# Bias products repeated on TensorE while it waits, in the exact steps and in the tail's own steps

## The chip, the cores and the metric

The kernel runs on all 8 cores of one Trainium2 chip. Each core works on 16 of the 128 sequences in full precision, and every core repeats the plain recurrence for all of them. The time is that of one execution in microseconds of the device, taken on the slowest of the eight cores. Nothing is exchanged between the cores during the run, so the time is the maximum of eight separate ones.

## What is computed

A tanh recurrence over 32 steps makes states `hs`, and a feed-forward layer with simulated quantisation is applied to them; its result is added to `x`:

```python
xw = einsum('ntd,dh->nth', x, Wx) + b
h  = tanh(xw_t + h @ Wh)                      # 32 steps, hs = all h
x  = act_qdq(hs)                              # scale = max|x| / 32767, over the whole tensor
up, gate = act_qdq(x @ Wup.T), act_qdq(x @ Wgate.T)
sig  = fixed_qdq_u16(sigmoid(gate))
gate = act_qdq(gate * sig);  o = act_qdq(gate * up)
return x_in + o @ Wdown.T
```

Each `act_qdq` needs the maximum over all 128 sequences. This is why every core computes all states, gates and ups, and keeps only its own 16 sequences for the output.

## The kernel before

**Two programs follow each other**, with a barrier of all engines between them. `exact_and_plain` runs 11 exact steps (`EXACT = 11`, t from 0 to 10). In an exact step the product of the state and Wh is summed in a fixed order of roundings: TensorE (PE) makes products that are rounded to a grid, ScalarE (ACT) copies them (L526), VectorE (DVE) forms prefix sums (L789), PE adds the low products on the same banks (L386), ACT copies those (L533) and negates the prefixes (L546), and DVE folds all into one sum (L799). DVE then computes tanh to the last bit (L823 to L902) and splits the new state (L781, L783). PE spreads the split state with 8 small products (L471), and DVE makes a diagonal form of it (L264, `h_diag`), from which PE makes the next grid products. The same is done one step ahead for x (`x_prod` in two banks, `x_links`), where ACT sums rows (`fold_x`, L557).

**The grid bias** is a product of `bias_in` (zero but for its first row) with 512 columns of ones (L372). It opens each grid product and puts a constant under it.

**Side work** is woven into the exact steps by slots: steps 0 to 2 make the plain recurrence for all sequences (L407, L408 on PE, L568 on ACT); step 3 turns the feed-forward weights; steps 4 to 7 make 48 tiles of up and gate for their maximum (L432 on PE, L590 on ACT, 12 in a step, `FIRST_TILE_STEP = 4`); steps 8 to 10 make the gate tiles again and keep them (`PEAK_STEP = 8`, L440 on PE, L598 on ACT). The tiles use two PSUM banks, so the tile after next waits until ACT has copied one. Each engine has one queue, which it works through in order, and the order of the code in each engine's block is the order of the queue.

**The tail** is the second program. Its 21 own steps (`own_step`, i from 0 to 20) finish the recurrence for the core's own sequences in plain precision: four 16-column matmuls on PE (L1159, L1160), then a tanh on ACT (L1200). Between them ACT computes sigmoids (L1205, two in each of i = 0 to 7), magnitudes (L1224, two in each of i = 0 to 3) and, from i = 8 on, copies one up tile a step (L1213), which PE made (`upper`, L1148). Seven up tiles go out early, in the steps of `EARLY_UPPER_STEPS`. `keep_clock` (L1166) repeats the bias product with 256 columns, into a bank that is not in use, 4 times in steps 0 to 3 and 5 times in step 4. DVE runs its chain of maxima beside that: `gate_sig` (L1299, L1302), `gs_integers` (L1314), `o_peak` (L1319, which waits for 8 up tiles copied by ACT), the own tokens (L1340, which waits for the last own step), and then the output. Six bias products of 512 columns (L517) stand at the end of the first program; 20, 24 and 14 of 256 columns stand near the end of the second.

Of the kernel before, what the change touches and what calls it, by code (L numbers as in the profile page):

```python
# [27 lines left out]
EXACT = 11  # L28
OWN = P // CORES
G = 4  # L30
# [27 lines left out]
def exact_and_plain(nc, inp, shared):  # L58
# [5 lines left out]
    with ExitStack() as ctx:  # L64
# [6 lines left out]
        def sem(name):  # L71
            return ctx.enter_context(nc.semaphore(name))

        X, H = 0, 1
# [5 lines left out]
        PLAIN_STEPS = -(-T // PLAIN_PER_STEP)  # L80
        TOKENS_STEP = PLAIN_STEPS
        FIRST_TILE_STEP = TOKENS_STEP + 1
# [4 lines left out]
        PEAK_STEP = FIRST_TILE_STEP + TILE_STEPS  # L87
# [51 lines left out]
        h_prod = psum("h_prod", [P, G, OWN * K])  # L139
# [15 lines left out]
        bias_in = shared["bias_in"]  # L155
# [6 lines left out]
        ones = shared["ones"]  # L162
# [54 lines left out]
        low_copied = [sem("x_low_copied"), sem("h_low_copied")]  # L217
# [54 lines left out]
        def bank_rows(b):  # L272
            return row_parts(PARTS)[b // PAIR]

# [12 lines left out]
        ROWS_BESIDE_GRID = (0, 0, 1, 2, 4)  # L287
        VECTOR_ROWS = {1: 2, 3: 3, 4: 2, 9: 3, 10: 2}
        X_ORDER = ((1, HALVES[0]), (0, HALVES[1]), (1, HALVES[1]))
        PARTS = 2  # L290
        def row_parts(n):
            return [slice(i * OWN // n, (i + 1) * OWN // n) for i in range(n)]
# [29 lines left out]
        def _(pool):  # L322
# [15 lines left out]
            def negate(c, u, i):  # L338

                pool.wait_ge(prefix_ready[c], PARTS * u + i + 1)  # L340
                rows = row_parts(PARTS)[i]
                nc.gpsimd.tensor_scalar(minus_slots(c)[:, rows, 0:P - 1], prefix_slots(c)[:, rows, 0:P - 1], -1.0, 1.0,  # L342
# [8 lines left out]
            for t in range(EXACT):  # L351
                negate(X, t, 0)
                if t == 0:
                    pool.wait_ge(x_ready, 4)
                pool.wait_ge(prefix_ready[H], PARTS * (t + 1))
                negate(X, t, 1)
# [10 lines left out]
        def _(pe):  # L367
# [22 lines left out]
            def x_grid(u, g):  # L390
                if g == 0 and u:
                    pe.wait_ge(x_diag_ready, u)

                if G * u + g >= X_BANKS:
                    pe.wait_ge(low_copied[X], G * u + g + 1 - X_BANKS)
                grid_bias(x_prod[:, g % X_BANKS, :])
                grid_products(X, x_prod[:, g % X_BANKS, :], g, u)

            def x_low(u, g):
                low_products(X, x_prod[:, g % X_BANKS, :], g, u)  # L400

            def plain(i):

                if i:
                    pe.wait_ge(plain_ready, i)
                z = side[i % SIDE_BANKS][:, 0:P]
                nc.tensor.matmul(z, wx[:, :], hs_all[:, i, :], start=True, stop=False)  # L407
                nc.tensor.matmul(z, wh[:, :], hs_all[:, i - 1, :] if i else cond_all[:, :],  # L408
                                 start=False, stop=True).then_inc(z_ready, 1)
# [55 lines left out]
            for t in range(EXACT):  # L465
                more_x = t + 1 < EXACT

                pe.wait_ge(h_split_ready, t + 1)
                for g in range(G):
                    for part in range(2):  # L470
                        last = nc.tensor.matmul(h_quarters[:, g, 0:OWN], select[:, part, g, :], h_split[:, part, :],  # L471
                                                start=(part == 0), stop=(part == 1))
                last.then_inc(quarters_ready, 1)

                for g in range(G - 1):
                    grid_bias(h_prod[:, g, :])
                if t == 0:
                    pe.wait_ge(weights_ready, 3)
                    for g in HALVES[0]:
                        x_low(0, g)  # L480
                    pe.wait_ge(x_first_diag, 2)
                    for g in HALVES[1]:
                        x_grid(0, g)
                    pe.wait_ge(whole_ready[H], 2)
                if t:
                    side_work(t, 0)
                for g in range(G):
                    pe.wait_ge(h_diag_ready if g < G // 2 else h_late_diag_ready, t + 1)
                    if g == G - 1:
                        grid_bias(h_prod[:, g, :])  # L490
                    grid_products(H, h_prod[:, g, :], g, t)
                if t == 0:
                    for g in HALVES[1]:
                        x_low(0, g)
                    pe.wait_ge(plain_loaded, 16 * 5)
                    side_work(t, 0)
                    pe.wait_ge(weights_ready, 6)
                side_work(t, GRID_SLOT)
                for g in range(G):
                    low_products(H, h_prod[:, g, :], g, t)  # L500
                if more_x:
                    for g in HALVES[0]:
                        x_grid(t + 1, g)
                slot = GRID_SLOT + 1
                side_work(t, slot)
                for part, half in X_ORDER:
                    for g in half:
                        slot += 1
                        side_work(t, slot)
                        if more_x:  # L510
                            (x_low if part else x_grid)(t + 1, g)
                for slot in range(slot + 1, SLOTS_PER_STEP):
                    side_work(t, slot)

# [5 lines left out]
        def _(act):  # L520
            def copy_grid(c, bank, g, u):
                act.wait_ge(grid_sums[c], G * u + g + 1)

                if u and g % PAIR == 0:
                    act.wait_ge(prefix_ready[c], PARTS * (u - 1) + g // PAIR + 1)
                nc.scalar.mul(bank_slots(grid_part[c], g), groups(bank), -1.0).then_inc(grid_copied[c], 1)  # L526
# [129 lines left out]
            for t in range(EXACT):  # L656
# [29 lines left out]
                if t:  # L686
                    fold_x(t, OWN // 2, OWN - VECTOR_ROWS.get(t, 0))
                for part, half in X_ORDER:
                    for g in half:
# [366 lines left out]
def feed_forward(nc, inp, shared, out):  # L1056
# [5 lines left out]
    BANKS = 7  # L1062
# [1 line left out]
    UPPERS = M * NCH  # L1064
    SIGMOID_STEPS = (M - 1) * NCH // 2
    MAGNITUDE_STEPS = NCH // 2
    EARLY_UPPER_STEPS = (0, 1, 2, 3, 5, 6, 7)
    FIRST_UPPERS = 2 * NCH + 2
    KEEP_CLOCK = [4 * (i < MAGNITUDE_STEPS) + 5 * (i not in EARLY_UPPER_STEPS) for i in range(BANKS + 1)]
    OWN_GATE_AT, OWN_UP_AT = FIRST_UPPERS, UPPERS + M  # L1070
    TILES = UPPERS + 2 * M
    HALF = CH // 2
    with ExitStack() as ctx:  # L1073
# [9 lines left out]
        bias_in, ones = shared["bias_in"], shared["ones"]  # L1083
        y = [psum(f"y{i}", [P, CH]) for i in range(BANKS)]
        z_own = psum("z_own", [P, CH])
# [56 lines left out]
        @block.tensor  # L1142
        def _(pe):
            def tile(at, weights, moving):

                if at >= BANKS:
                    pe.wait_ge(tile_copied, at - BANKS + 1)
                nc.tensor.matmul(y[at % BANKS][:, :], weights, moving, start=True, stop=True).then_inc(tile_y, 1)  # L1148

            def upper(n):  # L1150
                m, s = chunk(n)
                tile(upper_at(n), wT[:, 0, m, :], tokens[:, s])

            def own_step(i):
                t = EXACT + i

                if i:
                    pe.wait_ge(own_state, i)
                nc.tensor.matmul(z_own[:, 0:OWN], wx[:, :], xT_own[:, t, :], start=True, stop=False)  # L1159
                nc.tensor.matmul(z_own[:, 0:OWN], wh[:, :], hs_own[:, t - 1, :], start=False, stop=True) \  # L1160
                    .then_inc(own_z, 1)

            def keep_clock(n, bank):

                for _ in range(n):
                    nc.tensor.matmul(bank[:, 0:CH // 2], bias_in[:, :], ones[:, 0:CH // 2], start=True, stop=True)  # L1166

            for i in range(OWN_STEPS):
                own_step(i)
                if i < len(KEEP_CLOCK):  # L1170
                    keep_clock(KEEP_CLOCK[i], y[sum(j < i for j in EARLY_UPPER_STEPS)])
                if i in EARLY_UPPER_STEPS:
                    upper(EARLY_UPPER_STEPS.index(i))
                if SIGMOID_STEPS < i <= SIGMOID_STEPS + FIRST_UPPERS - BANKS:
                    upper(BANKS + i - SIGMOID_STEPS - 1)

            pe.wait_ge(own_tokens_ready, 1)
            for m in range(M):
                tile(OWN_GATE_AT + m, wT[:, 1, m, :], own_tokens)
            for n in range(FIRST_UPPERS, UPPERS):  # L1180
                upper(n)
            for m in range(M):
                tile(OWN_UP_AT + m, wT[:, 0, m, :], own_tokens)
            keep_clock(20, z_own)
            pe.wait_ge(own_product_ready, 1)
            keep_clock(24, z_own)
            pe.wait_ge(peak_ready, 2)
            keep_clock(14, z_own)
            for half, ready in enumerate((first_o_ready, last_o_ready)):
                pe.wait_ge(ready, 1)  # L1190
                for m in range(M):
                    last = nc.tensor.matmul(o_out[half][:, 0:HALF], wT[:, 2, m, :], own_o[:, m, halves[half]],  # L1192
                                            start=(m == 0), stop=(m == M - 1))
                last.then_inc(down_ready, 1)
# [230 lines left out]
```

## Time and profile before

| | us |
|---|---|
| median of 3 runs | 460.53 (460.48 to 461.37) |
| profiled execution | 460.92 |
| its span, from the first instruction to the last, slowest core (4) | 458.9 |
| fastest core (0) | 449.6 |
| DVE busy on core 4 | 418.9 (91%) |
| ACT busy on core 4 | 382.8 (83%) |
| PE busy on core 4 | 327.1 (71%) |

Engines: PE is TensorE's matmuls, PEld its weight loads, DVE VectorE, ACT ScalarE, POOL GpSimd. PEclk is the granted clock of TensorE as a share of 2.4 GHz. It has two levels, 1.0 (2.4 GHz) and 0.5 (1.2 GHz), and a value between them is a mean over a stretch that has both. In a timeline, the idle time of the engine ahead of an instruction and what ended it stand in brackets. Times in the trace count from the span's start. On core 4 the exact steps end at 388 to 391 us, and the rest is the tail.

### The profile page before, as it was taken

The numbers are of one execution on the slowest core, as the hardware profiler recorded it, in microseconds if no ns is written. First come the engines' busy times: TensorE is split into PE (matmuls) and PEld (weight loads), VectorE is DVE, ScalarE is ACT, GpSimd is POOL, SyncE is SP. The second block draws the span as 40 slices with busy tenths as digits, with TensorE's granted clock in tenths as the row PEclk, the third lists the DMA queues.
The fourth block names the chain that finished last, engine by engine and source line by source line (L and its number), as shares of the span: only waits on it lengthen the run. The fifth ranks groups of instructions, "written<-read, shape, count | busy, mean of one in ns | idle before, by whom it ended". The sixth has DMA issues, their size and how long they took to land. (4 is left out here: it accounts for less than half of the span.)

```text
span 458.9 us, 4655 instructions; the slowest of 8 cores (449.6 to 458.9 us)
## 1 busy us (share of the span) xinstructions
PE 327.1 (71%) x1490; PEld 239.9 (52%) x1490; DVE 418.9 (91%) x617; ACT 382.8 (83%) x752; POOL 73.5 (16%) x47
## 2 busy tenths in 40 slices
PE   2937867947854767956956966966875846789887
PEld 2926756846744543733733643653563622556556
DVE  8899999899999988699999899899989799895885
ACT  6688597797798498998997998998898999974871
POOL 0133140140113140140140140140110110000000
PEclk9988795987885597987996996996987986956998
DMA  8400000000000000000000000000000000000000
GB/s 208 145 1 1 0 1 0 1 1 1 1 0 0 0 2 1 0 0 1 0 1 0 1 0 1 2 1 0 0 2 1 0 1 0 1 0 1 0 0 23
DMA packets 1896, 4.59 MB, mean 10 GB/s; under 512 B 464, under 2 KB 1104, under 8 KB 1744
## 3 DMA queue, kind: packets, MB, share of 16 engines
q1 hardware_dynamic: 1872, 4.30, 3.4%
q8 instruction: 11, 0.18, 0.2%
q14 instruction: 13, 0.11, 0.1%
HBM read 4.04 MB, written 0.26 MB: 9 GB/s over the span
## 5 line engine op out<-in xcount | busy, mean ns | idle before, releaser
L557 ACT ACTIVATE x_links<-x_links 128x384 f32<-128x384 f32 x156 | 80.3, 551 | 0.0
L342 POOL TENSOR_SCALAR x_links<-x_links 128x1016 f32<-128x1016 f32 x22 | 34.9, 1588 | 281.8 <-DVE x_links L789 189.7
L799 DVE TENSOR_REDUCE h_sums<-h_links 128x8 f32<-128x3064 f32 x22 | 72.5, 3336 | 2.9 <-ACT h_links L546 2.8
L432 PE MATMUL side<-hs_all,wT 128*128 128x512 f32 x96 | 54.4, 681 | 26.2 <-ACT gate L590 26.2
L386 PE MATMUL x_prod<-x_diag,st_hh 128*128 128x256 f32 x88 | 39.6, 450 | 25.0 <-ACT x_grid_part L526 25.0
L789 DVE TENSOR_TENSOR_SCAN x_links<-keep,x_grid_part 128x1024 f32<-128x1024 f32 x22 | 50.3, 2286 | 1.6 <-ACT x_grid_part L526 1.6
L789 DVE TENSOR_TENSOR_SCAN h_links<-keep,h_grid_part 128x1024 f32<-128x1024 f32 x22 | 49.0, 2268 | 0.0
L533 ACT COPY x_links<-x_prod 128x512 f32<-128x512 f32 x44 | 37.8, 867 | 10.9 <-PE x_prod L386 9.9
L539 ACT ACTIVATE x_links<-x_links 128x512 int8<-128x512 uint8 x22 | 42.7, 1943 | 0.4
L372 PE MATMUL x_prod<-ones,bias_in 128*128 128x512 f32 x44 | 26.3, 597 | 21.7 <-DVE st_all L770 8.7
L590 ACT ACTIVATE gate<-side,scale 128x512 f32<-128x512 f32 x48 | 32.6, 697 | 9.5 <-PE side L432 9.2
L440 PE MATMUL side<-hs_all,wT 128*128 128x512 f32 x48 | 28.3, 713 | 16.8 <-ACT gate L598 16.8
L386 PEld LDWEIGHTS x_prod<-x_diag,st_hh 128*128 128x128 f32 x88 | 21.2, 241 | 36.1 <-ACT x_grid_part L526 30.8
L432 PEld LDWEIGHTS side<-hs_all,wT 128*128 128x128 f32 x96 | 18.9, 215 | 39.3 <-ACT gate L590 32.0
L264 POOL TENSOR_TENSOR x_diag<-mask,x_piece 128x2048 fp32r<-128x2048 f32 x10 | 36.4, 3645 | 7.1 <-issue 7.1
L546 ACT ACTIVATE h_links<-h_links 128x1016 f32<-128x1016 f32 x22 | 35.9, 1630 | 0.0
L557 ACT ACTIVATION_READ_ACCUMULATOR x_links<-x_links 128x1 f32 x156 | 35.6, 228 | 0.0
L264 DVE TENSOR_TENSOR h_diag<-mask,h_prod 128x1024 fp32r<-128x1024 f32 x22 | 25.8, 1213 | 10.4 <-PE h_prod L471 10.4
L533 ACT COPY h_links<-h_prod 128x512 f32<-128x512 f32 x44 | 34.6, 885 | 0.3 <-PE h_prod L386 0.3
L526 ACT ACTIVATE h_grid_part<-h_prod 128x512 f32<-128x512 f32 x44 | 25.2, 600 | 9.4 <-PE h_prod L379 9.4
L407 PE MATMUL side<-hs_all,wx 128*128 128x128 f32 x64 | 16.6, 347 | 22.2 <-ACT hs_all L568 22.2
L1148 PE MATMUL y<-hs_all,wT 128*128 128x512 f32 x48 | 30.7, 744 | 0.0
(197 smaller groups left out, 945.8 us busy)
## 6 DMA issues: line engine op xcount, KB each, us to landing
hs_all<-in_xT_all SPq DMA_DIRECT2D x1, 2048.0 KB, 12.3
gate<-in_w_ffn SPq DMA_DIRECT2D x1, 576.0 KB, 13.7
gate<-in_x_rep SPq DMA_DIRECT2D x1, 352.0 KB, 3.4
gate<-in_wx_rep SPq DMA_DIRECT2D x1, 256.0 KB, 3.6
gate<-in_wh_rep SPq DMA_DIRECT2D x1, 256.0 KB, 5.9
xT_own<-in_xT_own SPq DMA_DIRECT2D x1, 256.0 KB, 13.8
out<-o_sum SPq DMA_DIRECT2D x2, 128.0 KB, 1.7
wx<-in_wx SPq DMA_DIRECT2D x1, 64.0 KB, 3.6
```

The source lines that it names most:

```text
L264: return engine.tensor_tensor(diagonal(c, u)[:, :, rows, :], mask[:, :].unsqueeze(1).unsqueeze(1).broadcast_to(shape), quarters.unsqueeze( ...
L342: nc.gpsimd.tensor_scalar(minus_slots(c)[:, rows, 0:P - 1], prefix_slots(c)[:, rows, 0:P - 1], -1.0, 1.0, ALU.mult, ALU.mult).then_inc(neg ...
L386: last = nc.tensor.matmul(out[:, s], st[c][:, g, :], diagonals(c, u, g, b), start=False, stop=(st is st_ll), skip_group_check=True)
L432: nc.tensor.matmul(side[n % SIDE_BANKS][:, :], wT[:, j, m, :], token_chunk(c), start=True, stop=True).then_inc(y_ready, 1)
L533: nc.scalar.copy(bank_slots(low_slots(c), g), groups(bank)).then_inc(low_copied[c], 1)
L539: nc.scalar.activation(x_last_bytes(I8)[:, rows, late_links], x_last_bytes(U8)[:, rows, late_links], ACT.Copy, scale=-128.0).then_inc(x_ma ...
L546: nc.scalar.mul(minus_slots(c)[:, rows, 0:P - 1], prefix_slots(c)[:, rows, 0:P - 1], -1.0) \
L557: nc.scalar.activation(row, row, ACT.Copy, accum_out=xw[:, u, n:n + 1]).then_inc(x_rows_summed, 1)
L590: nc.scalar.activation(y_stage[:, i, :], side[n % SIDE_BANKS][:, :], ACT.Abs, scale=scale[:, HS:HS + 1]) \
L789: v.tensor_tensor_scan(links[c][:, rows, :].rearrange("p n (k a) -> p (n k) a", a=3)[:, :, 1], keep[:, :, :].rearrange("p n k -> p (n k)") ...
L799: return v.tensor_reduce(h_sums[:, rows], links[H][:, rows, 0:CHAIN - 1], AX.X, ALU.add)
L1148: nc.tensor.matmul(y[at % BANKS][:, :], weights, moving, start=True, stop=True).then_inc(tile_y, 1)
```

## The change

A `keep_clock(t, place)` is added to PE's queue in the exact steps. It waits until ACT has copied the last low products of the step (`low_copied[H]`), since it writes into their first bank, and then repeats the bias product with 512 columns. Place 0 stands after the two x grid products of the next step and ahead of the side work; place 1 behind the first x low products; place 2 behind the second. Counts by step: 8 at place 0 in steps 1 and 2; none in steps 0 and 3; 15 at place 1 in step 4; 9 and 18 at places 0 and 1 in steps 5 to 7; 14 and 14 at places 0 and 2 in step 8; 4 and 15 at places 0 and 1 in step 9; 24 at place 0 in step 10. In the tail's own steps the counts go from 4, 4, 4, 4, 5 to 4, 6, 6, 6, 13, 1, 1, 8, 1, the last early up tile goes from own step 7 to own step 8, and 30 products stand where 20 stood behind the last tile. No other engine gets or loses an instruction, and no DMA is touched.

```diff
+        KEEP_CLOCK = {t: (0, 0, 0) for t in range(EXACT)}
+        KEEP_CLOCK.update({t: (8, 0, 0) for t in range(1, PLAIN_STEPS)})
+        KEEP_CLOCK[FIRST_TILE_STEP] = (0, 15, 0)
+        KEEP_CLOCK.update({t: (9, 18, 0) for t in range(FIRST_TILE_STEP + 1, PEAK_STEP)})
+        KEEP_CLOCK[PEAK_STEP] = (14, 0, 14)
+        KEEP_CLOCK[PEAK_STEP + 1] = (4, 15, 0)
+        KEEP_CLOCK[PEAK_STEP + 2] = (24, 0, 0)
...
+            def keep_clock(t, place):
+
+                n = KEEP_CLOCK[t][place]
+                if n:
+                    pe.wait_ge(low_copied[H], G * (t + 1))
+                for _ in range(n):
+                    nc.tensor.matmul(h_prod[:, 0, :], bias_in[:, :], ones[:, :], start=True, stop=True)
...
                 if more_x:
                     for g in HALVES[0]:
                         x_grid(t + 1, g)
+                keep_clock(t, 0)
                 slot = GRID_SLOT + 1
                 side_work(t, slot)
-                for part, half in X_ORDER:
+                for n, (part, half) in enumerate(X_ORDER):
                     for g in half:
                         slot += 1
                         side_work(t, slot)
                         if more_x:
                             (x_low if part else x_grid)(t + 1, g)
+                        if n == 0 and g == half[0]:
+                            keep_clock(t, 1)
+                    if n == 0:
+                        keep_clock(t, 2)
...
-    EARLY_UPPER_STEPS = (0, 1, 2, 3, 5, 6, 7)
+    EARLY_UPPER_STEPS = (0, 1, 2, 3, 5, 6, 8)
     FIRST_UPPERS = 2 * NCH + 2
-    KEEP_CLOCK = [4 * (i < MAGNITUDE_STEPS) + 5 * (i not in EARLY_UPPER_STEPS) for i in range(BANKS + 1)]
+    KEEP_CLOCK = (4, 6, 6, 6, 13, 1, 1, 8, 1)
...
-            keep_clock(20, z_own)
+            keep_clock(30, z_own)
```

## Rows read from the trace of the kernel before

**Rows 1.** The page, core 4: engines' busy time; TensorE's granted clock in 40 slices.
```profile
PE 327.1 (71%) x1490; PEld 239.9 (52%) x1490; DVE 418.9 (91%) x617; ACT 382.8 (83%) x752; POOL 73.5 (16%) x47
...
PEclk9988795987885597987996996996987986956998
```
**Rows 2.** View of the cores: span and mean granted clock.
```profile
core 4: 458.9 us, clock 0.829
...
core 7: 451.5 us, clock 0.841
```
**Rows 3.** Waits of DVE on core 4: us in total, times, longest.
```profile
DVE h_diag L264 <- PE h_prod L471: 10.4, 6, 3.7
DVE x_links L1319 <- ACT up_abs L1213: 5.1, 1, 5.1
DVE h_sums L799 <- ACT h_links L546: 2.8, 3, 1.4
DVE z L823 <- ACT x_links L557: 2.3, 4, 1.3
...
DVE real L1322 <- PEq L64: 1.4, 1, 1.4
...
DVE own_tokens_int L1340 <- ACT hs_own L1200: 1.1, 1, 1.1
```
**Rows 4.** Stretches of core 4: length, busy time by engine, granted clock, DMA.
```profile
232.00:239.00 7.00, 3.19 (x14) 1.64 (x12) 7.00 (x3) 7.00 (x14) 5.17 (x2) 1.00 0.00 0
239.00:246.00 7.00, 1.86 (x2) 0.84 (x3) 7.00 (x3) 6.40 (x21) 0.00 (x0) 0.54 0.00 0
...
376.00:386.00 10.00, 3.02 (x4) 1.30 (x5) 9.56 (x21) 9.54 (x26) 0.00 (x0) 0.51 0.00 0
403.00:421.00 18.00, 17.64 (x47) 10.80 (x46) 15.41 (x12) 9.09 (x20) 0.41 (x1) 0.53 0.00 0
```
**Rows 5.** Stretches of core 7's own steps, columns as in rows 4.
```profile
402.00:406.00 4.00, 4.00 (x13) 2.36 (x11) 3.96 (x2) 3.24 (x7) 0.00 (x0) 0.57 0.00 0
406.00:423.00 17.00, 16.48 (x77) 10.48 (x76) 15.94 (x15) 11.69 (x28) 0.41 (x1) 1.00 0.00 1
```
**Rows 6.** Timeline of PE on core 4, own steps: start, length, instruction, [idle before].
```profile
400.35 0.84 PE L1166 MATMUL y<-ones,bias_in 128*128 128x256 f32 x5
402.30 0.40 PE L1159 MATMUL z_own<-xT_own,wx 128*128 128x16 f32 x2 [1.12 <-ACT hs_own L1200]
...
416.32 2.06 PE L1148 MATMUL y<-hs_all,wT 128*128 128x512 f32 x2
...
422.29 1.10 PE L1148 MATMUL y<-hs_all,wT 128*128 128x512 f32 x2
```
**Rows 7.** Timeline of DVE on core 4: starts of steps 2, 5 and 10.
```profile
87.07 1.22 DVE L264 TENSOR_TENSOR h_diag<-mask,h_prod 128x1024 fp32r<-128x1024 f32 x1 [1.63 <-PE h_prod L471]
...
189.81 2.35 DVE L264 TENSOR_TENSOR h_diag<-mask,h_prod 128x1024 fp32r<-128x1024 f32 x2 [3.70 <-PE h_prod L471]
...
363.42 2.35 DVE L264 TENSOR_TENSOR h_diag<-mask,h_prod 128x1024 fp32r<-128x1024 f32 x2 [2.53 <-PE h_prod L471]
```
**Rows 8.** Timeline of PE on core 4, step 6, and its gate tiles in step 10.
```profile
232.10 0.39 PE L379 MATMUL x_prod<-ones,bias_out 128*128 128x512 f32 x1
232.32 1.88 PE L432 MATMUL side<-hs_all,wT 128*128 128x512 f32 x4
237.04 0.39 PE L386 MATMUL x_prod<-x_diag,st_hh 128*128 128x256 f32 x1 [2.84 <-ACT x_grid_part L526]
...
244.14 3.78 PE L432 MATMUL side<-hs_all,wT 128*128 128x512 f32 x4 [6.11 <-ACT gate L590]
...
382.98 5.55 PE L440 MATMUL side<-hs_all,wT 128*128 128x512 f32 x8 [11.20 <-ACT gate L598]
```
**Rows 9.** Timeline of ACT on core 4, step 6.
```profile
233.52 1.58 ACT L533 COPY h_links<-h_prod 128x512 f32<-128x512 f32 x2
...
243.37 1.29 ACT L590 ACTIVATE gate<-side,scale 128x512 f32<-128x512 f32 x2
...
246.25 0.69 ACT L590 ACTIVATE gate<-side,scale 128x512 f32<-128x512 f32 x1 [0.85 <-PE side L432]
247.95 0.69 ACT L590 ACTIVATE gate<-side,scale 128x512 f32<-128x512 f32 x1 [1.02 <-PE side L432]
```

## The prediction, made before the changed kernel was run

> **What bounds the kernel now.** I read the page first: DVE is busy 91% of the span, ACT 83%, PE 71%, and the granted clock dips to half in most steps [rows 1]. So the change, which gives only PE more to do, can pay only where a slow PE makes DVE wait. I therefore read all waits of DVE on the slowest core, and not PE's. Two kinds hang on PE. At the start of an exact step DVE waits for the eight small products of L471, six times, 10.4 us together. In the tail `o_peak` waits 5.1 us and the own tokens 1.1 us for ACT, and ACT waits for PE there [rows 3]. Then I compared the cores, since the slowest sets the time: core 7 runs the same program in 7.4 us less than core 4 [rows 2].
>
> **Where the two cores differ.** In the own steps core 4 runs 18 us at a mean clock of 0.53, core 7 only the 4 us from 402 to 406 at 0.57 and then 17 us at 1.00 [rows 4, 5]. An up tile takes PE 2.06 us at half clock and 1.10 us at full clock [rows 6]; the own steps go by the tile, so each gets longer by about a microsecond, and ACT reaches the eighth up tile late. PE looks busy there (17.64 of 18 us), but the slow clock makes the busy time. Ahead of the fall stands the thin place: own step 4 has no up tile, five bias products (0.84 us) and then 1.12 us idle [rows 6].
>
> **Tail, part by part.** Own steps 1 to 3 get two products more each. A product of 256 columns costs (0.84 - 0.28)/4, about 0.14 us, where 0.28 is a single one's length as the same row implies, so 0.28 us a step; ACT has two sigmoids and two magnitudes to do before it asks for the next state, which covers it. Own step 4 goes from 5 to 13, 8 x 0.14 = 1.1 us, exactly the idle 1.12 us [rows 6]. Steps 5, 6 and 8 get one product, 0.14 us. In step 7 eight products (1.1 us) take the place of an up tile (1.10 us), which moves to step 8, into the wait for ACT's first copy. None of this is late for ACT at full clock; the thinnest step now has more columns than the ones through which core 7 stayed at 1.00. What goes: the 5.1 us and the 1.1 us, and a few tenths by which the last sigmoids come late, on core 4. DVE is next in line: on core 7, whose tail shows how it is without the long fall, it waits nowhere for up tiles. The 30 products for 20 stand ahead of a wait for DVE; cost nothing, or at most 10 x 0.14 = 1.4 us if that cover were gone. **Term: 6.5 us** (5.5 to 6.8).
>
> **Exact steps, where the product pays.** Step 6 is the pattern, and steps 4, 5, 7 and 9 repeat it. The clock is 1.00 from 232 to 239 and 0.54 from 239 to 246 [rows 4], after PE stood idle for 6.11 us until ACT, behind its row sums, copied a tile [rows 8]. The four matmuls of the next two tiles then take 3.78 us where the same four took 1.88 us, and ACT waits 0.85 and 1.02 us for them [rows 8, 9]. That lateness of 1.9 us runs through the alternation of PE and ACT to L471, and DVE sees it at the next step's start.
> The cost in the queue: one product of 512 columns takes 0.22 us at full clock (232.10 to 232.32, [rows 8]). Place 0 can start when the low products are copied, at 235.10 [rows 9]: 9 x 0.22 = 2.0 us, to 237.1. Queued behind it are the two tiles that used to run at 232.32 (1.88 us, to 239.0), the x low products (six of 256 columns, 6 x 0.11 = 0.7 us, to 239.7) and the 18 products of place 1 (4.0 us, to 243.7). ACT frees the tile bank at about 244.1, when PE's next tile starts [rows 8], so all of it lies in PE's idle time with 0.4 us to spare; ACT does not want the two delayed tiles before 243.37 [rows 9]. POOL and the DMA queues are not touched. Step 4 starts 15 x 0.22 = 3.3 us after the x low products into an idle time of the same kind; step 8 has 28 and step 9 has 19 in two idle times each.
>
> **What of it reaches DVE.** The six waits are 1.63 us at step 2, 3.70 at step 5, 2.53 at step 10 [rows 7], and so 10.4 - 7.9 = 2.6 us at steps 6, 7 and 8 together. With 1.9 us regained in each step the last three vanish: I take 2.4. At step 5 the gain is at most 1.9 of 3.70, since PE is still in its queue of tiles when the state comes: I take 1.5. At step 10 likewise: 1.9 of 2.53. At step 2 I take half of 1.63, 0.8, because only 8 products (1.8 us) stand in the idle time of step 1 and the plain recurrence behind them is thin. Sum 6.6 us. DVE's waits for ACT (2.8 and 2.3 us, [rows 3]) have their largest part in step 4, behind step 3, which gets nothing; step 9's share, up to 1.4 us for the fold and something for z, is ACT being late from step 8: I take 1.2. The barrier wait of 1.4 us [rows 3] is ACT finishing its gate tiles after DVE; in step 10 PE idles 11.20 us and 24 products fill 5.3 of them, so the eight matmuls (5.55 us, clock 0.51, [rows 4, 8]) get only partly faster: 0.3. **Term: 8.1 us.** Both ends: 1.5 us, if the clock falls in what is left of each idle time, to 11 us.
>
> **What speaks against the full term.** In front of place 0, PE now idles from 232.4 to 235.1 us, 2.7 us, because the tiles that filled this time stand behind the wait. The nearest row is the idle time of 2.84 us at 237.04, through which core 4 kept its full clock [rows 8, 4]; but step 6 reached it after more work. Some cores will lose the clock there and run the first products at half of it. They then end about 1.7 us later, that is 245.4, 1.3 us late for ACT, against 1.9 us regained. So it costs most of one step's gain and hardly more. The slowest of eight cores is one that has less luck: I take 0.4 us off.
>
> **Sum.** 6.5 + 8.1 - 0.4 = 14.2 us. The profiled execution is 460.92 us, 2.0 us more than its span, and 0.4 us above the median of 460.53. 460.9 - 14.2 = 446.7; less a few tenths for that 0.4, the forecast is **446.5 us**. Its own range, from the ends above, is 442 to 451.
>
> **A rule to weigh.** The own steps and the tiles run on all eight cores at once, and the rows show 1.00 on core 7 from 406 to 423 [rows 5]; nothing between full and half is held in any stretch that I read. The Trainium skill (TensorE: Matmul & The Clock Gate, section Part 1: The HAM clock gate) says that a current limiter takes a die to 13/16 of the clock when three of its cores run dense matmuls, and that operands of all zeros do not trip it. By that rule, an estimate from its figure, dense stretches would take 16/13 as long, and more products would bring them on. The bias products have one row of 128 that is not zero, so it would hardly apply.
>
> **Rivals.**
> (a) *The exact steps give nothing*: the clock falls in the idle time that is left in front of place 0 and behind place 1, or another wait of DVE takes over. Then only the tail and the 1.5 us remain: 460.7 - 6.5 - 1.5 = about 453. Base of these sums is 460.7, the profiled time less the same few tenths. For it: the 2.7 us of new idle time, and step 10's rest of 11.2 - 5.3 = 5.9 us. Against it: the 2.84 us survived.
> (b) *The tail still falls on some core*: the cores pass the thin place at different moments, so that core 4 lost 18 us of full clock there and core 7 under 4 [rows 4, 5]. Then 460.7 - 8.1 + 0.4 = 453. Against it: eight products more in own step 4.
> (c) *Slower: PE's queue blocks ACT.* If the clock is half while the products run, one takes 0.44 us. In steps 5 to 7 the 27 products, four tile matmuls and the low products, all at half clock, take 11.9 + 3.8 + 1.3 = 17.0 us from 235.1, to 252.1, 8.0 us late for ACT; three such steps are 24 us, against 14.2 us gained, so about 470. It decides once PE is more than 1.9 us late in a step. Against it: PE climbed to 1.00 within a few us of dense work each time.
> (d) *The chip answers the extra work with less clock.* More PE activity on all cores brings a lower clock in the dense stretches than the 1.00 of before. The nearest rows are those at half: the own steps run as core 4's do now on every core, and DVE's 10.4 us of waits stay. The time is then that of before, 458 to 463. The limiter of the page above would be one such mechanism, between the levels and milder.
> (e) *It does not do what it says*: the products run, the clock does not change; 460.5.
>
> **Chances.** Forecast 0.64; (a) 0.14; (b) 0.07; (c) 0.07; (d) 0.04; (e) 0.04. The range must leave out no more than 0.2: it takes in the forecast's own and (a) and (b): 441.5 to 454.0. A measurement of this kernel tells about 0.2% (0.9 us) from no change. Faster: 0.64 + 0.14 + 0.07 and a share of (d), 0.87. Same: 0.05. Slower: (c) and a rest of (d), 0.08.
>
> **What would show it.** The wait of L1319 on `up_abs` gone on every core, and the own steps at 1.00; spans of the cores closer together than the 9 us of before; L264's waits at steps 6, 7 and 8 gone, about 2 us left at step 5; step 4's waits as before; ACT's waits of 0.85 and 1.02 us gone. Wrong would be: L264's waits unchanged with a full clock (then PE was not the cause), or a first tile after place 1 that starts later than ACT's copy by over 1 us.

## The result and the profile after

The changed kernel takes 448.64 us, the median of 4 runs (447.54 to 449.50), where the kernel before, run beside it, takes 460.8 us: a ratio of 0.9737, 95% interval [0.9703, 0.9771]. It is faster, as forecast; 446.5 us was forecast, and 448.64 lies inside the range of 441.5 to 454.0 and inside the forecast's own range. The profiled execution took 447.54 us, the shortest of the four, 13.4 less than the 460.92 of the one before. In some executions of most kernels here, two or more cores sit at a lower granted clock for much of the time and the execution is several us longer; the ratios leave such executions out, and a "median of all" holds them. The page of the changed kernel, of core 5, whose span is that of core 4: busy time, the granted clock, and the repeated products.

```profile
PE 354.9 (80%) x1708; PEld 266.7 (60%) x1708; DVE 418.7 (94%) x617; ACT 382.6 (86%) x752; POOL 73.5 (16%) x47
...
PEclk9997996996895589989989989999969988999988
...
L416 PE MATMUL h_prod<-ones,bias_in 128*128 128x512 f32 x183 | 53.5, 450 | 19.8 <-ACT h_links L554 19.8
```

Against [rows 1], PE has 28 us more work and DVE 418.7 us for 418.9: what went was DVE's waiting. (The insertions move the lines: L264 stays, L432 is L448 now, L471 is L487, L799 is L820, L1319 is L1340.) The cores, where [rows 2] had 7.4 us between the two shown:

```profile
core 4: 445.7 us, clock 0.901
...
core 6: 443.1 us, clock 0.900
```

These two are the ends; all eight lie within 2.6 us, where they lay within 9.3 before. The waits of DVE on core 4, which answer to [rows 3]:

```profile
DVE h_diag L264 <- PE h_prod L487: 2.9, 2, 1.9
DVE own_product L1375 <- ACT own_gate_int L1272: 2.6, 1, 2.6
DVE h_sums L820 <- ACT h_links L567: 2.6, 3, 1.2
DVE z L844 <- ACT x_links L578: 2.1, 3, 1.3
DVE o_sum L1391 <- PE y L1213: 2.0, 1, 2.0
DVE real L1343 <- PEq L64: 1.1, 1, 1.1
DVE o_sum L1391 <- PE z_own L1213: 1.1, 1, 1.1
DVE x_links L810 <- ACT x_grid_part L547: 1.1, 1, 1.1
```

This list closes the account. `h_diag` waits 7.5 us less, and four of its six waits are gone. `up_abs` (5.1 us), the own tokens (1.1 us) and a `sig` of 0.4 us are gone: 6.6 us. The fold, z, the first `x_links` (1.6 us before) and the barrier give 0.2 + 0.2 + 0.5 + 0.3 = 1.2 us. Two waits near the end grew: `own_product` from 1.3 to 2.6 us and the two of `o_sum` together from 2.5 to 3.1 us, 1.9 us given back. 7.5 + 6.6 + 1.2 - 1.9 = 13.4 us, and core 4's span is 13.2 us shorter.

One part of it may be chance. Of the four waits that are gone, the one at step 2 (1.63 us on core 4) was there on five of the eight cores before (0.8 to 1.6 us) and on none here; but in a second profile of the changed kernel, reported below, four cores have it again (1.0 to 1.7 us). Core 4 in that profile:

```profile
86.76 2.35 DVE L264 TENSOR_TENSOR h_diag<-mask,h_prod 128x1024 fp32r<-128x1024 f32 x2 [1.72 <-PE h_prod L487]
```

The waits at steps 5 and 10 shrink on all eight cores in both profiles (to 1.8 to 1.9 and about 1.0 us); those at steps 6 to 8 are gone on all cores but one (1.33 us at step 6, once).

Stretches of core 4 (length, busy time by engine, granted clock; compare [rows 4]), then PE and ACT in step 6 and PE in step 10 (compare [rows 8, 9]):

```profile
230.00:234.00 4.00, 3.24 (x8) 2.59 (x9) 4.00 (x2) 4.00 (x10) 4.00 (x2) 0.62 0.00 0
234.00:246.00 12.00, 12.00 (x48) 7.96 (x47) 11.79 (x19) 10.70 (x29) 0.27 (x1) 0.99 0.00 0
403.00:417.00 14.00, 12.21 (x56) 7.57 (x56) 13.17 (x15) 9.93 (x23) 0.41 (x1) 1.00 0.00 0
```
```profile
230.76 3.91 PE L416 MATMUL h_prod<-ones,bias_in 128*128 128x512 f32 x9 [2.56 <-ACT h_links L554]
234.51 1.88 PE L448 MATMUL side<-hs_all,wT 128*128 128x512 f32 x4
...
236.95 4.28 PE L416 MATMUL h_prod<-ones,bias_in 128*128 128x512 f32 x18
241.07 1.88 PE L448 MATMUL side<-hs_all,wT 128*128 128x512 f32 x4
...
365.70 8.18 PE L416 MATMUL h_prod<-ones,bias_in 128*128 128x512 f32 x24 [3.78 <-ACT h_links L554]
373.71 6.49 PE L456 MATMUL side<-hs_all,wT 128*128 128x512 f32 x12
```
```profile
239.03 1.27 ACT L611 ACTIVATE gate<-side,scale 128x512 f32<-128x512 f32 x2
...
242.13 0.69 ACT L611 ACTIVATE gate<-side,scale 128x512 f32<-128x512 f32 x1 [1.08 <-PE side L448]
242.99 0.69 ACT L611 ACTIVATE gate<-side,scale 128x512 f32<-128x512 f32 x1 [0.17 <-PE side L448]
```

The clock does fall in the new idle time ahead of place 0 (nine products take 3.91 us, not 2.0), is full again by 234 us, and stays there: both groups of tiles take 1.88 us, where the second took 3.78. ACT waits 1.08 + 0.17 us, not 0.85 + 1.02 and then 0.59 more at its next copy, which is gone too. The row of before:

```profile
249.23 0.85 ACT L533 COPY x_links<-x_prod 128x512 f32<-128x512 f32 x1 [0.59 <-PE x_prod L386]
```

So ACT has 1.2 us back in step 6 (0.85 + 1.02 + 0.59 - 1.08 - 0.17). In the tail, 0.53 has become 1.00.

**A level that was not there before.** The granted clock on cores 4 and 6, at the end:

```profile
core 4: us, PE busy (x) PEld busy (x) DVE busy (x) ACT busy (x) POOL busy (x), PEclk, DMA share, GB/s
...
424.00:434.00 10.00, 9.87 (x50) 7.24 (x49) 7.38 (x4) 5.07 (x7) 0.00 (x0) 0.81 0.00 0
434.00:443.00 9.00, 7.54 (x41) 6.24 (x39) 5.31 (x10) 1.77 (x2) 0.35 (x1) 0.81 0.03 9
...
core 6: us, PE busy (x) PEld busy (x) DVE busy (x) ACT busy (x) POOL busy (x), PEclk, DMA share, GB/s
...
424.00:434.00 10.00, 9.13 (x60) 7.42 (x58) 8.72 (x4) 4.26 (x6) 0.00 (x0) 1.00 0.00 0
```

Cores 0 to 5 hold 0.81 from about 420 us to the end; cores 6 and 7 stay at 1.00, and their `own_product` and `o_sum` waits are those of before (1.3 and 2.5 us). So the 1.9 us given back belong to the 0.81.

### The profile page after: what moved, and what is told of

It is laid out like the page before. It is cut to its first block and busy times, and to the rows that moved or that the text cites. A ratio compares the mean times of both kernels' runs of the same rounds, so it can differ in the third digit from the quotient of the medians.

```text
span 445.7 us, 5091 instructions; the slowest of 8 cores (443.1 to 445.7 us)
## 1 busy us (share of the span) xinstructions
PE 354.9 (80%) x1708; PEld 266.7 (60%) x1708; DVE 418.7 (94%) x617; ACT 382.6 (86%) x752; POOL 73.5 (16%) x47
## 5 line engine op out<-in xcount | busy, mean ns | idle before, releaser
L820 DVE TENSOR_REDUCE h_sums<-h_links 128x8 f32<-128x3064 f32 x22 | 72.5, 3336 | 2.6 <-ACT h_links L567 2.6
L416 PE MATMUL h_prod<-ones,bias_in 128*128 128x512 f32 x183 | 53.5, 450 | 19.8 <-ACT h_links L554 19.8
L416 PEld LDWEIGHTS h_prod<-ones,bias_in 128*128 128x128 f32 x183 | 39.1, 220 | 30.7 <-ACT h_links L554 22.3
L448 PE MATMUL side<-hs_all,wT 128*128 128x512 f32 x96 | 47.2, 600 | 5.5 <-ACT gate L611 5.5
L394 PE MATMUL x_prod<-x_diag,st_hh 128*128 128x256 f32 x88 | 36.3, 412 | 9.2 <-ACT x_grid_part L547 9.2
L380 PE MATMUL x_prod<-ones,bias_in 128*128 128x512 f32 x44 | 24.9, 567 | 17.9 <-DVE st_all L791 8.7
L264 POOL TENSOR_TENSOR x_diag<-mask,x_piece 128x2048 fp32r<-128x2048 f32 x10 | 36.4, 3646 | 7.0 <-issue 7.0
L547 ACT ACTIVATE x_grid_part<-x_prod 128x512 f32<-128x512 f32 x44 | 25.5, 617 | 4.4 <-PE x_prod L387 4.3
L264 DVE TENSOR_TENSOR h_diag<-mask,h_prod 128x1024 fp32r<-128x1024 f32 x22 | 25.7, 1211 | 3.2 <-PE h_prod L487 2.9
L385 PE MATMUL h_prod<-h_diag,st_all 128*128 128x256 f32 x88 | 22.4, 341 | 7.4 <-DVE h_diag L264 7.4
L394 PEld LDWEIGHTS x_prod<-x_diag,st_hh 128*128 128x128 f32 x88 | 18.5, 210 | 16.2 <-ACT x_grid_part L547 11.3
```

What stands on the lines that cost most here:

```text
L264: return engine.tensor_tensor(diagonal(c, u)[:, :, rows, :], mask[:, :].unsqueeze(1).unsqueeze(1).broadcast_to(shape), quarters.unsqueeze( ...
L394: last = nc.tensor.matmul(out[:, s], st[c][:, g, :], diagonals(c, u, g, b), start=False, stop=(st is st_ll), skip_group_check=True)
L416: nc.tensor.matmul(h_prod[:, 0, :], bias_in[:, :], ones[:, :], start=True, stop=True)
L448: nc.tensor.matmul(side[n % SIDE_BANKS][:, :], wT[:, j, m, :], token_chunk(c), start=True, stop=True).then_inc(y_ready, 1)
L820: return v.tensor_reduce(h_sums[:, rows], links[H][:, rows, 0:CHAIN - 1], AX.X, ALU.add)
```

## The experiments

**The two halves, each alone.**

```diff
 e1, e1b: -EARLY_UPPER_STEPS = (..., 6, 8)              +(..., 6, 7)
          -KEEP_CLOCK = (4, 6, 6, 6, 13, 1, 1, 8, 1)    +(4, 4, 4, 4, 5, 0, 0, 0)
          -keep_clock(30, z_own)                        +keep_clock(20, z_own)
 e2, e2b: -keep_clock(t, 0), (t, 1), (t, 2) of the exact steps; the tail as changed
```

> The products in the exact steps alone, with the tail as before. If the two halves of the change add up, this takes what the changed kernel's trace shows ahead of the tail: 6.6 us before step 10 starts, 1.5 us at step 10's start and 0.3 us at the barrier, 8.4 us in all, so about 452.5 us, and some core still falls to half clock in its own steps (DVE waits 2 to 5 us for up_abs). The rival, that the exact products also carry the full clock through the own steps, gives about 447 us. A second rival, that the clock of 0.81 seen at the end of the changed kernel comes from the products in the exact steps, would show it here too.

> The tail's new counts alone, exact steps as before. Expected: the wait for up_abs gone on every core, 6.6 us less than before, about 454.3 us. If the clock of 0.81 in the last 25 us comes from all cores reaching their dense up tiles together, now that none falls behind in its own steps, it appears here as well and gives back about 2 us (own product waits 2.6 us instead of 1.3, output sums 3.1 instead of 2.5): 456.3 us. If it comes from the products in the exact steps, the tail's clock stays at 1.00 and the time is 454.3.

The exact part alone: 447.71 us profiled (median of all 462.01), spans of 443.2 to 445.9 us. There the old tail was at half clock for only about 3.4 us in the own steps of most cores, 6.8 us at most, and not at all on core 4. The tail part alone: 456.6 us in the one of five executions without such cores (median of all 463.54); in the profile cores 4 and 5 were at 0.81 for most of the time from about 390 us on, and the other six have spans of 449.5 to 452.0 us with no wait for `up_abs`. Read by themselves, these say that the tail's part is worth almost nothing beside the exact part. So both were run again.

> The exact steps' products with the old tail, once more, beside the other half on one chip. The first trace of it had no core with a long fall in its own steps (3.4 or 6.8 us at half clock), against 17 us on three cores of the kernel before. Two readings: the old counts leave it to the moment at which a core enters its own steps (then among these eight cores and over the runs some fall for 17 us, the slowest tail is near 98 us and the time 450 to 453), or the fall is gone with the exact products (about 447.7 us).

> The tail's new counts alone, once more. Expected: 6.6 us less than before on the cores that used to fall, slowest core about 452.3 us, time 454.3. The first trace had 93.3 to 96.2 us from step 10's start to the end on the six cores whose clock knew only its two levels, and no wait for up_abs there.

The second runs: 451.75 us for the exact part alone (median of all; ratio 0.9799 [0.9751, 0.9848]) and 456.58 us for the tail part alone (0.9924 [0.9902, 0.9947]). In the profile of the exact part alone, seven cores have 443.7 to 446.9 us and core 6 has 453.0; this execution took 454.83 us, and the ratio leaves it out. The own steps of core 6, and those of core 7:

```profile
400.00:412.00 12.00, 11.63 (x31) 7.40 (x31) 11.53 (x7) 6.17 (x14) 0.00 (x0) 0.50 0.00 0
412.00:416.00 4.00, 4.00 (x16) 2.40 (x16) 2.75 (x4) 2.34 (x6) 0.41 (x1) 0.87 0.00 0
```
```profile
396.00:400.00 4.00, 4.00 (x11) 2.16 (x11) 3.96 (x2) 3.64 (x8) 0.00 (x0) 0.57 0.00 0
400.00:420.00 20.00, 18.21 (x84) 11.60 (x83) 18.68 (x18) 14.21 (x33) 0.41 (x1) 1.00 0.00 0
```

The fall comes at the same place on both, about 12 us into the own steps, behind the thin step 4; it lasts under 4 us on one core and about 13.5 us on the other. Over the five profiles with the old tail (40 cores), 32 cores fall to half clock 12 or 17 us into their own steps, nine of them for 13 to 17 us. Beside the exact part as changed, such a long fall hit none of eight cores in the first profile and one in the second. The time is the maximum, so one such core is enough. Over the nine profiles with the new counts (72 cores) none has this fall: in this run of the tail part alone the own steps take 31.2 us on all cores. (Some cores with the new counts, 1 to 3 in the changed kernel's profile, are at half clock for 3.3 us just behind the start of the own steps, which makes them 0.3 us longer.) Against the kernel before in the same session (459.81 us) the halves bring 8.1 us by the medians or 9.2 by the ratio, and 3.5 us by the ratio, together 11.6 to 12.7, and the change 12.2.

**The order of the queue without the products.** The waits stay, the loop makes no product, and the tail is the old one:

```diff
                 if n:
                     pe.wait_ge(low_copied[H], G * (t + 1))
-                for _ in range(n):
+                for _ in range(0):
                     nc.tensor.matmul(h_prod[:, 0, :], bias_in[:, :], ones[:, :], start=True, stop=True)
```

> Tail as before; in the exact steps the added wait for the last low copies stays at each place, and no product is issued. It tells the order of the queue from the clock. If the gain comes from the clock, the time is that of before, 460.5, or up to 1 us longer, since the tiles behind place 0 are now held back in front of an idle time. If the new order were what helps (tiles later, x products first), the starts of steps 6 to 8 lose their waits here too: about 458 or less.

460.06 us, ratio 0.9991 [0.9961, 1.0020]. Core 4's waits are those of [rows 3]:

```profile
DVE h_diag L264 <- PE h_prod L487: 10.1, 6, 3.9
DVE x_links L1340 <- ACT up_abs L1234: 5.1, 1, 5.1
```

So it is the products, and not the later place of the tiles behind a wait, that gain.

**Too many products.** Place 1 of steps 5 to 7 gets 36 instead of 18:

> Rival (c) of the prediction at its price: 36 products instead of 18 at place 1 of steps 5 to 7, 18 x 0.22 = 4.0 us more in PE's queue in each. In the changed kernel PE is 1.3 us later than ACT's first tile copy in step 6 and L487 of step 7 ends just as DVE has done its prefix sums, so nothing covers them: DVE should wait about 4 us at the starts of steps 6, 7 and 8, 12 us in all, about 459 us. If PE had time to spare there, the time would stay within 2 us of the changed kernel's.

458.98 us, ratio to the kernel before 0.9961 [0.9939, 0.9983]. On core 5, PE and ACT in step 6, and then DVE's starts of steps 6 to 8:

```profile
239.97 8.34 PE L416 MATMUL h_prod<-ones,bias_in 128*128 128x512 f32 x36
248.15 1.88 PE L448 MATMUL side<-hs_all,wT 128*128 128x512 f32 x4
```
```profile
249.21 0.69 ACT L611 ACTIVATE gate<-side,scale 128x512 f32<-128x512 f32 x1 [3.55 <-PE side L448]
```
```profile
224.73 1.22 DVE L264 TENSOR_TENSOR h_diag<-mask,h_prod 128x1024 fp32r<-128x1024 f32 x1 [3.92 <-PE h_prod L487]
...
261.59 1.22 DVE L264 TENSOR_TENSOR h_diag<-mask,h_prod 128x1024 fp32r<-128x1024 f32 x1 [2.52 <-PE h_prod L487]
...
299.83 2.35 DVE L264 TENSOR_TENSOR h_diag<-mask,h_prod 128x1024 fp32r<-128x1024 f32 x2 [3.93 <-PE h_prod L487]
```

Eighteen products more are 4.1 us more in front of the tiles; ACT waits 3.55 us, and 3.92 + 2.52 + 3.93 = 10.4 us of waiting at the starts of three steps eat nearly all of the gain, at a full clock. This is rival (c), made to happen.

**Is place 0 needed?** In steps 5 to 7 it is emptied, `(9, 18, 0)` to `(0, 18, 0)`:

> As the changed kernel, without the 9 products at place 0 in steps 5 to 7 (place 1 keeps its 18). My theory: what pays is the full clock from about 244 us on in step 6, when PE makes the tiles that ACT waits for; place 1 alone ends 2 us before that, so the waits at the starts of steps 6 to 8 stay gone and the time is within 1 us of the changed kernel's 447.5 to 449.5. The rival, that the idle time in front must be bridged by place 0, has the clock at half again in front of the tiles and the waits at the starts of steps 6 to 8 back: 2.6 us more.

452.14 us profiled (median of all 455.78). Cores 4 and 5 held 0.81 from 245 to 405 us (spans 450.4 and 448.4 us). The other six have 442.6 to 445.3 us and no wait of L264 at steps 6 to 8. Core 0, the starts of steps 6 and 7:

```profile
222.07 2.33 DVE L264 TENSOR_TENSOR h_diag<-mask,h_prod 128x1024 fp32r<-128x1024 f32 x2
256.26 2.32 DVE L264 TENSOR_TENSOR h_diag<-mask,h_prod 128x1024 fp32r<-128x1024 f32 x2
```

Its steps 6, 7 and 8 take 34.2, 34.2 and 34.7 us from `h_diag` to `h_diag`, where core 4 of the changed kernel has 34.4, 34.3 and 34.7. So place 1 alone carries those steps, and the nine products ahead of it bring nothing that these cores show. The time of the whole, expected within 1 us of the changed kernel's, is not settled: in each of the five executions two or more cores sat at a lower clock.

**Where 0.81 comes from.** First the changed kernel once more, then three edits. `e7` takes dense operands for the products in the exact steps, `st_all[X][:, 0, :]` for `bias_in` and 512 columns of `st_all[H]` for `ones`; it writes to the same bank, which nothing reads before it is opened again. `e9` takes out the products near the end of the tail, 30, 24 and 14 to 0. `e5` is in the next part.

> The changed kernel itself, to have it beside the others on the same chip. Expected where it was: 447.5 to 449.5 us, slowest span near 445.7, every core within 3 us of the others, DVE's waits at the starts of steps 6 to 8 gone and 1.9 us at step 5. If the clock of 0.81 comes with the change, the last 25 us show it again on most cores; if it was a passing state of that execution, a profile without it has 2 us less in the tail (own product waits 1.3 us).

> The changed kernel with the same number of products of the same size in the exact steps, but the array holds a full matrix of weights and 512 full columns stream through it, where the bias matrix is zero but for one row. If only the number of columns counted, the time is the changed kernel's. If the clock of 0.81 answers the current that the array draws (the rival (d) of the prediction), it comes already in the exact steps, on more cores, and the time is 3 to 12 us longer.

> The changed kernel without the 30, 24 and 14 bias products behind the last up tile. In its traces the clock of 0.81 starts at 420 to 423 us, among the dense up tiles and ahead of these products, so they can't be what brings it: it should start at the same place. DVE's wait for the own product (2.6 us, PE's tiles at 0.81) stays, and the output products run at half clock instead of 0.81: up to 1 us longer, 448.5 to 450. The rival, that these products hold the 0.81, gives 1.00 back at the end and about 447.

The changed kernel again: 448.95 us, 0.9738 [0.9701, 0.9775]; this time 0.81 is there on all eight cores, beginning between 420 and 423 us. Dense products: two of five executions, 448.51 and 449.39 us, give 0.9738 [0.9681, 0.9796], and there the time is the same; in the profile, of the first of the two, 0.81 comes at the same moment, on cores 0, 1, 6 and 7 alone, and not before it. In the other three (456.22 to 462.02 us; median of all 456.22) two or four cores have spans of 452.1 to 460.2 us at mean clocks of 0.84 to 0.87, as the dense rival would have it; of the changed kernel's four executions beside them none has such cores. No trace of these three was kept, and five against four executions don't settle whether the dense operands brought it. Without the end products: 449.17 us, 0.9767 [0.9748, 0.9786]. I had expected 0.81 to come here too, since it begins ahead of those products. It did not, on any core. Core 2:

```profile
424.00:430.00 6.00, 4.34 (x11) 1.60 (x9) 5.35 (x5) 5.66 (x9) 0.00 (x0) 1.00 0.00 0
430.00:434.00 4.00, 0.00 (x0) 0.00 (x0) 3.34 (x2) 0.53 (x1) 0.00 (x0) 0.96 0.00 0
434.00:438.00 4.00, 0.00 (x0) 0.00 (x0) 3.39 (x7) 0.05 (x1) 0.36 (x1) 0.50 0.00 0
438.00:443.00 5.00, 3.41 (x8) 2.79 (x9) 1.89 (x3) 1.72 (x2) 0.00 (x0) 0.50 0.00 0
```

PE idles from 428.3 to 439.6 us and the last matmuls run at half clock: `own_product` waits 1.3 us, as at full clock, and `o_sum` 3.1 + 1.6 us. What is saved on the one is lost on the other, and the time stays. The doubled place 1 moved the level with the tail (430 to 433 us, all cores). The tail part alone shows it on cores 2 and 3 and not on core 1:

```profile
432.00:440.00 8.00, 7.94 (x38) 5.52 (x36) 5.56 (x4) 4.86 (x7) 0.00 (x0) 0.81 0.00 0
```
```profile
432.00:440.00 8.00, 7.45 (x49) 6.05 (x48) 6.71 (x4) 4.10 (x6) 0.00 (x0) 1.00 0.01 2
```

So 0.81 in the tail does not need the exact steps' products, nor operands full of data in them, and it starts inside the dense up tiles behind `hs_own`, 37.5 to 40 us after the own steps begin. With the old tail (before, the two runs of the exact part alone, the waits alone, and the old tail with the new starts below) no profile shows it there. With the new tail and the end products it begins there on some or all cores in six profiles, and in two it does not: without place 0 (all eight cores end at 1.00) and in the first profile of the tail part alone (its cores 4 and 5 were at 0.81 long before, the other six have none). So its absence in the single profile without end products may be the same chance, and what brings it is open.

**The wait that the forecast ascribed wrongly.** At step 9, DVE waits for ACT at the fold in the changed kernel as before (1.22 us against 1.4). PE on core 4:

```profile
321.52 1.06 PE L487 MATMUL h_prod<-h_split,select 128*128 128x16 f32 x8 [2.18 <-DVE h_split L804]
...
324.84 0.80 PE L385 MATMUL h_prod<-h_diag,st_all 128*128 128x256 f32 x2 [1.34 <-DVE h_diag L264]
325.43 0.63 PE L387 MATMUL h_prod<-ones,bias_out 128*128 128x512 f32 x1
```

PE stood idle for 2.18 and 1.34 us at the step's start and made the grid products at half clock (0.63 us for what takes 0.39). The edit puts products there, at the end of step 8 and beside the diagonals of steps 4 and 9, and beside step 3:

```diff
+        KEEP_CLOCK[TOKENS_STEP] = (0, 1, 0)
+        AT_END = {TOKENS_STEP: 3, PEAK_STEP: 8}            # TOKENS_STEP is step 3
+        BESIDE_DIAG = {TOKENS_STEP + 1: 5, PEAK_STEP + 1: 5}
...
+                bias_products(BESIDE_DIAG.get(t, 0))       # ahead of a step's first grid bias
...
+                    if n == 1 and t == TOKENS_STEP:
+                        bias_products(10)                  # ahead of the second low half of x
+                bias_products(AT_END.get(t, 0))            # behind the step's last side work
```

> The changed kernel, and bias products also ahead of the grid products of steps 4 and 9: 10 and 3 late in step 3, 8 at the end of step 8, 5 beside the diagonals in each. The changed kernel still waits 1.2 us (fold) and 1.3 or 0.4 us (z) for ACT there, with PE's grid products at half clock. My theory now: these two steps have no tile maxima on DVE, so DVE comes to the fold early and sees ACT, which follows PE's grid banks at half clock (0.85 us a bank instead of 0.43). At full clock ACT is about 1 us earlier in each: 2 us off, 445.5 to 447.5. The rival, that the length of ACT's own work sets the fold in these steps, leaves both waits as they are.

446.66 us, ratio 0.9692 [0.9646, 0.9737], the fastest kernel measured; its interval and that of the changed kernel overlap, so the 2 us between them are likely but not settled by times alone. Its profile has the mechanism:

```profile
317.87 2.41 PE L423 MATMUL h_prod<-ones,bias_in 128*128 128x512 f32 x8
320.75 1.06 PE L494 MATMUL h_prod<-h_split,select 128*128 128x16 f32 x8 [0.47 <-DVE h_split L815]
...
324.40 0.39 PE L390 MATMUL h_prod<-ones,bias_out 128*128 128x512 f32 x1
```
```profile
331.87 3.35 DVE L831 TENSOR_REDUCE h_sums<-h_links 128x8 f32<-128x3064 f32 x1 [0.17 <-ACT h_links L578]
```

The grid products are at 0.39 us, the fold waits 0.17 us, and step 9 takes 30.6 us from `h_diag` to `h_diag` instead of 31.7. Here 0.81 is seen on cores 2 and 3 alone, and so most cores save the 1.9 us too: of the 3.5 us by which core 4's span is shorter (442.2 against 445.7), 1.05 are the fold of step 9, 0.6 that of step 4 and 1.9 the 0.81 that did not come. So part of the 2 us between the two times may be that chance.

**The same with the old tail**, to price the tail's counts once the exact steps run well:

> The products at the step starts (the run with them took 446.7 us) together with the old tail. If the tail's new counts are worth their 6.6 us on the slowest core, this is slower than 446.7, up to 451. If the exact products have already moved the cores out of the long fall, and the unbroken full clock of the new tail ends in the 0.81 that gives 2 us back, this is the fastest: 443.5 to 446.

452.09 us, 0.9829 [0.9805, 0.9853]: 5.4 us more than with the new counts by the medians, 6.3 by the ratios (each against the kernel before on its own chip). In its profile seven cores have 441.7 to 445.6 us and core 2 has 449.6, with 17.1 us at half clock from 12.2 us into its own steps, and this wait:

```profile
DVE x_links L1351 <- ACT up_abs L1245: 5.2, 1, 5.2
```

## Why the prediction was right, and where it was not

**The cause** held. A slow PE made DVE wait; with the order kept and the products gone the waits are back, and with them the mean clock of core 4, 0.829 as before.

**The tail's term** (6.5 us) measures 6.6 us on core 4: 5.1 + 1.1 + 0.4. By times, on the slowest of eight cores, it is 3.5 us without the exact part, 3.1 us beside it (451.75 - 448.64), and 5.4 to 6.3 us in the last pair of runs: the forecast took core 4's loss for that of the slowest core in every execution, and the old tail does not always have a core that falls for long. The place of the fall, behind the thin own step 4, was read rightly for core 4; on others it came at 17 us. No run tells which of the new counts, the moved tile or the ten products at the end removed it. The step that failed is its last one, that DVE is next in line and waits as on core 7: 1.9 us came back at `own_product` and `o_sum`.

**The exact steps' term** (8.1 us), piece by piece. Step 2: 0.8 said, 1.63 measured on core 4, but part of it is luck: the wait is back on four cores of the second profile, and no run tells what the products of steps 1 and 2 are worth. Step 5: 1.5 said, 3.70 - 1.86 = 1.8. Steps 6 to 8: 2.4 said, 2.6. Step 10: 1.9 said, 2.53 - 1.01 = 1.5; its 24 products ran mostly at half clock (8.18 us). Barrier: 0.3, as said. **Step 9: 1.2 said, about 0.1 measured.** The forecast took DVE's wait at the fold for lateness that ACT brings along from step 8. In fact steps 4 and 9 have no tile maxima on DVE, which reaches the fold early and meets grid products made at half clock in the same step; products at that place took the wait away. The misses at steps 9 and 10 (1.5 us) and the surplus of steps 2, 5 and 6 to 8 (1.3 us) nearly cancel, by luck. In all, 8.7 us came back ahead of the tail on core 4 (7.5 + 1.2, with 0.5 at the first `x_links` that nobody had forecast) where 8.1 - 0.4 was said, and 6.6 in the tail where 6.5 was said; less the 1.9 us given back, 13.4 were measured and 14.2 forecast. The median of four executions lies 1.1 us above the profiled one, and so 2.1 us above the forecast.

**What the gain of a step was read from** was too large in one term: 1.9 us regained in each step, where ACT's waits in step 6 give 1.2. It was enough all the same, since DVE's waits at the starts of steps 6 to 8 were 0.3, 1.3 and 1.0 us. Two of the signs that the prediction named came out against it. ACT's waits of 0.85 and 1.02 us were to be gone, and 1.08 + 0.17 us are left. And a first tile behind place 1 over 1 us later than ACT's copy was to mean that it was wrong: the tile starts at 241.07 us, ACT's first copy ends at about 239.7, 1.4 us earlier, and the gain came nevertheless. That sign contradicts the prediction's own 1.3 us for a core that loses the clock ahead of place 0.

**The new idle time ahead of place 0** lost the clock, as was feared, on core 4, and place 1 ran behind it at full clock: the tile was 1.4 us late where 1.3 us was worked out. **The product's price** held at full clock (18 in 4.28 us, 0.24 each with their start, for 0.22 said). **The 30 products for 20** ran behind cover: with the 24 behind them they end at 435.9 us and PE then waits 1.3 us for DVE, and the kernel without any of them takes the same time.

## What to carry to other kernels

When an engine looks busy in its tiles, compare the same tile's length between cores and between stretches before calling it the bound: here 18 us of busy PE were at a mean clock of 0.53, and a cheap product repeated while PE waits was worth 12 us of 460. Such products pay only inside idle time that is measured, in the queue in which they stand: with 4.1 us more of them in each of three steps, 10 us of waits came back at the next steps' starts. And where the time is the maximum of eight cores, look for the stretch whose outcome differs from core to core; more products in the thin own step and its neighbours removed a fall of the clock that cost a core up to 6.6 us and the slowest of eight 3 to 6 us. Last, a wait that went away on the core that was profiled may be chance: look at the same wait on all cores and in a second profile, as for step 2 here.

## What the runs showed that I had not expected

The granted clock has a third level, 0.81, beside 1.0 and 0.5, and cores took it in neighbouring pairs (4 and 5 in two runs, 2 and 3 in two, 0, 1, 6 and 7 in one, 0 to 5, or all eight). In the tail it was seen only with the new counts, from 37.5 to 40 us after the own steps' start. A pair that held it for 160 us was several us slower (spans of 450.4 and 448.4 us against 442.6 to 445.3 beside them). The half clock of the old tail, on the other hand, began 12 us into the own steps on most cores and 17 us on some, and lasted from under 4 us to 17 us. What brings the third level, and whether dense operands in the exact steps make it commoner, stays open.
